# A gated mixture-of-experts feed-forward in a one-core kernel: softplus as one activation, a six-bank order of pieces, and results written in place in PSUM

### What is the reference?

```
def _inl(ctrl, x, v, mu):
    alpha_raw, beta_raw, gate_raw = jnp.split(ctrl, 3, axis=-1)
    alpha, beta, gate = sigmoid(alpha_raw), softplus(beta_raw), sigmoid(gate_raw)
    v_next = alpha * v - beta * (x - mu)
    return x + DT * gate * v_next, v_next

logits = _gelu(xf @ w_r1 + b_r1) @ w_r2 + b_r2
top_p, top_i = jax.lax.top_k(softmax(logits), 2)         # normalised to sum 1
for _ in range(2):
    ctx = concatenate([integrated, v])
    shared = _inl(_gelu(ctx @ w_s1 + b_s1) @ w_s2 + b_s2, integrated, v, mu)
    routed = sum over the two chosen e of top_p[e] *
             _inl(_gelu(ctx @ w1[e] + b1[e]) @ w2[e] + b2[e], integrated, v, mu)
    x_next, v_next = sw * shared + (1 - sw) * routed
    halt = sigmoid(_gelu(x_next @ w_h1 + b_h1) @ w_h2 + b_h2)
    refined = _gelu(x_next @ w_f1 + b_f1) @ w_f2 + b_f2
    integrated = integrated + halt * refined * integration_weight
    v = v_next
```

### What was edited?

Softplus becomes one ACT activation. In iteration 1 gate's tanh is written in place in PSUM, in iteration 2 alpha's tanh and beta's softplus are; DVE reads them there and its instruction frees the bank. One ring of six banks serves hidden layers, beta, gate, alpha, refine and halting, and each engine's order of pieces is written out by hand, pieces of the two halves interleaved. Second-layer weights are read from W in 64-row groups, without the padded copy. Both halves' hidden layers start ahead of the routing weights. Some of the sums over units are made as pair adds on DVE. Top-2 is found by compares and reductions over all tokens at once (in the fourth feed-forward too). Pool's `roots()` goes ahead of `masks(1)`, and the residual of this feed-forward is two adds of 512 columns in place of eight of 128.

```
-            masks(1)
             roots()
+            masks(1)
             root()
...
-            nc.gpsimd.memset(XNF, 0.0).then_inc(s_pad, 1)
-            link(nc.gpsimd.memset(WE2P, 0.0))
-            nc.gpsimd.tensor_copy(WE2P[0:HID1, 0::2, :], pairs[0:HID1, :, :]).then_inc(s_pad, 1)
-            nc.gpsimd.tensor_copy(WE2P[HID1:P, 1::2, :], pairs[HID1:P, 0:NE // 2, :]).then_inc(s_pad, 1)
...
 # ACT
+            def betas(p, es):
+                for e in es:
+                    src = held["beta", p, e] = r6.take(act)
+                    i = 9 * p + UN.index(e) - SP_SLOTS
+                    if i >= 0 and p < NC:
+                        sum1_free(act, i // 9, UN[i % 9])
+                    nc.scalar.activation(SP_OF(p, e) if p < NC else src[:, :], src[:, :], ACT.Softplus,
+                                         bias=be2[:, e, 1:2]).then_inc(s_sp[p], 1)
+            def gates(p, es):
+                for e in es:
+                    src = held["gate", p, e] = r6.take(act)
...
+                    nc.scalar.activation(src[:, :] if p < NC else GT_OF(e), src[:, :], ACT.Tanh,
+                                         bias=BE2H[:, 3 * e + 2:3 * e + 3], scale=0.5).then_inc(s_gt[p], 1)
...
+            hidden(0, (0, 1, 2, 3, 4))
+            hidden(1, (0, 1, 2, 3, 4))
+            act.wait_ge(s_log, 1)
+            nc.scalar.activation(EXPL, LOG, ACT.Exp).then_inc(s_el, 1)
+            betas(0, (NE, 0, 1, 2, 3))
+            gates(0, (NE, 0, 1, 2, 3, 4, 5))
+            betas(0, (4, 5, 6, 7))
+            betas(1, (NE,))
+            gates(0, (6, 7))
+            gates(1, (NE,))
+            betas(1, (0, 1, 2, 3, 4, 5, 6, 7))
+            gates(1, (0, 1, 2, 3))
+            refine(0)
+            halting(0)
...
-            def exponentials(i):
-                for u in range(3 * i, 3 * i + 3):
-                    act.wait_ge(s_mn, u + 1)
-                    nc.scalar.activation(SP_OF(u), SP_OF(u), ACT.Exp).then_inc(s_ex, 1)
...
 # TensorE
+            def control(p, part, es, emptied):
+                for e in es:
+                    j, r = e // 2, HID1 * (e % 2)
+                    f = 3 * D * j + part * D
+                    pe.wait_ge(s_h[p], j + 1)
+                    bk = r6.fill(pe, emptied, nth(e))
+                    nc.tensor.matmul(bk[:, :], w("we2", f, f + D, rows=HID1, row0=r),
+                                     HIDR[r:r + HID1, j, half(p % NC)], start=True, stop=True).then_inc(s_f6, 1)
...
+            hidden(0, (0, 1, 2))
+            router()
+            hidden(0, (3, 4))
+            hidden(1, (0, 1, 2, 3, 4))
+            betas(0, (NE, 0, 1, 2, 3))
+            gates(0, (NE,))
+            weight_rows()
...
 # DVE
-            def clamped(i):
...
-                    nc.vector.tensor_scalar(SP_OF(u), bank[u % 3][:, :], be2[:, u % (NE + 1), 1:2], CLAMP,
-                                            ALU.add, ALU.min).then_inc(s_mn, 1)
-            def softplus(i):
...
-                    nc.vector.scalar_tensor_tensor(SP_OF(u), bank[u % 3][:, :], be2[:, u % (NE + 1), 1:2], SP_OF(u),
-                                                   ALU.add, ALU.max).then_inc(s_bm, 1)
+            def first(p, es):          # iteration 1: softplus * weight
+                        nc.vector.tensor_tensor(sp, sp, wgt[:, :], ALU.mult).then_inc(s_t1[p], 1)
...
+            def second(p, es):         # iteration 1: (tanh + 1) * that, tanh read from PSUM
+                    nc.vector.scalar_tensor_tensor(AT_OF(e), held["gate", p, e][:, :], 1.0, SP_OF(p, e), ALU.add,
+                                                   ALU.mult).then_inc(s_t2[p], 1)
...
+            def pair2(p, e):
+                dve.wait_ge(s_t2[p], nth(e + 1))
+                nc.vector.tensor_tensor(AT_OF(e), AT_OF(e), AT_OF(e + 1), ALU.add).then_inc(s_p2[p], 1)
...
-            for t in range(NT):
-                residual(3, t, rb.take(dve)[:, 0:D])
+            for c in range(NC):
+                src = rb.take(dve)
+                nc.vector.scalar_tensor_tensor(X[:, 4 * c:4 * c + 4, :], src[:, :].rearrange("p (t d) -> p t d", t=4),
+                                               GATE[:, 3:4], X[:, 4 * c:4 * c + 4, :], ALU.mult,
+                                               ALU.add).then_inc(s_eb, 1)
```

More of the change, by code:

```diff
@@ L337, in program @@
         s_sel = sem("s_sel")
[L338 to L344, removed]
+        s_f6 = sem("s_f6")
+        s_h = [sem(f"s_h{p}") for p in range(4)]
+        s_sp = [sem(f"s_sp{p}") for p in range(4)]
+        s_gt = [sem(f"s_gt{p}") for p in range(4)]
+        s_at = {p: sem(f"s_at{p}") for p in (2, 3)}
+        s_rf = [sem(f"s_rf{p}") for p in range(4)]
+        s_hl = [sem(f"s_hl{p}") for p in range(4)]
+        s_tt = {p: sem(f"s_tt{p}") for p in (2, 3)}
+        s_t1 = [sem(f"s_t1{p}") for p in range(4)]
+        s_t2 = [sem(f"s_t2{p}") for p in range(4)]
+        s_p1 = [sem(f"s_p1{p}") for p in range(4)]
+        s_p2 = [sem(f"s_p2{p}") for p in range(4)]
+        s_a1 = [sem(f"s_a1{p}") for p in range(4)]
+        s_a2 = [sem(f"s_a2{p}") for p in range(4)]
         s_pad = sem("s_pad")
@@ L390, in rings, with __init__, fill, take @@
                     Ring((2, 3), s_fk, s_ek), Ring((0, 1), s_fd, s_ed))
[L392 to L399, removed]
+        class Mixed:
+            def __init__(self, banks, full):
+                self.banks, self.full, self.freed, self.n = banks, full, [], 0
+            def fill(self, eng, emptied, value):
+                k = len(self.banks)
+                if len(self.freed) >= k:
+                    eng.wait_ge(*self.freed[-k])
+                self.freed.append((emptied, value))
+                return bank[self.banks[(len(self.freed) - 1) % k]]
+            def take(self, eng):
                 self.n += 1
-                return bank[self.banks[(self.n - 1) % 2]]
+                eng.wait_ge(self.full, self.n)
+                return bank[self.banks[(self.n - 1) % len(self.banks)]]
+        def six_banks():
+            return Mixed((0, 1, 2, 3, 6, 7), s_f6)
         def weight_ring():
-            return WeightRing((4, 5), s_fw, s_t1)
+            return Mixed((4, 5), s_fw)
+        held = {}
+        def sum1_free(eng, p, e):
+            if p < NC:
+                eng.wait_ge(s_t2[p], nth(e))
+            if e - 1 in PAIR1[p]:
+                eng.wait_ge(s_p1[p], PAIR1[p].index(e - 1) + 1)
+            else:
+                eng.wait_ge(s_a1[p], 1 if e == NE else ADDS1[p].index(e) + 1)
+        def sum2_free(eng, p, e):
+            if e - 1 in PAIR2[p]:
+                eng.wait_ge(s_p2[p], PAIR2[p].index(e - 1) + 1)
+            else:
+                eng.wait_ge(s_a2[p], 1 if e == NE else ADDS2[p].index(e) + 1)
         def loop_rings(ra, rb):
@@ L577, in _, with add1 @@
[L577 to L591, removed]
+            def add1(p, e):
+                h, k = half(p % NC), ADDS1[p].index(e)
+                acc = VEL if p < NC else BACC
+                if e in PAIR1[p]:
+                    pool.wait_ge(s_p1[p], PAIR1[p].index(e) + 1)
+                else:
+                    pool.wait_ge(s_t1[p], nth(e))
+                if k >= 1:
+                    pool.wait_ge(s_a1[p], k)
+                nc.gpsimd.tensor_tensor(acc[:, h], SP_OF(p, NE) if k == 0 else acc[:, h], SP_OF(p, e),
+                                        ALU.add).then_inc(s_a1[p], 1)
@@ new lines, in add2 @@
+            def add2(p, e):
+                h, k = half(p % NC), ADDS2[p].index(e)
+                if e in PAIR2[p]:
+                    pool.wait_ge(s_p2[p], PAIR2[p].index(e) + 1)
+                else:
+                    pool.wait_ge(s_t2[p], nth(e))
+                if k >= 1:
+                    pool.wait_ge(s_a2[p], k)
+                nc.gpsimd.tensor_tensor(GACC[:, h], AT_OF(NE) if k == 0 else GACC[:, h], AT_OF(e),
+                                        ALU.add).then_inc(s_a2[p], 1)
@@ new lines, in _ @@
+            add1(0, 0)
+            add1(0, 1)
+            add1(0, 2)
+            add1(0, 3)
+            add2(0, 0)
+            add2(0, 2)
+            add2(0, 3)
+            add1(0, 4)
+            add2(0, 4)
+            add1(0, 6)
+            add1(0, 7)
+            add2(0, 6)
+            add1(1, 2)
+            add1(1, 3)
+            add2(1, 0)
+            add1(1, 0)
+            add2(1, 1)
+            add2(1, 2)
+            add1(1, 4)
+            add2(1, 3)
+            add1(1, 5)
@@ new lines, in _ @@
+            add2(1, 4)
+            add2(1, 6)
+            add1(1, 6)
+            add2(1, 7)
+            add1(2, 0)
+            add2(2, 0)
+            add2(2, 2)
+            add2(2, 3)
+            add1(2, 2)
+            add1(2, 4)
+            add1(2, 5)
+            add2(2, 4)
+            add2(2, 6)
+            add2(2, 7)
+            add2(3, 0)
+            add2(3, 1)
+            add1(2, 6)
+            add1(2, 7)
+            add1(3, 0)
+            add1(3, 1)
+            add2(3, 2)
@@ L592, in _ @@
+            add2(3, 4)
```

(348 more changed lines are left out.)

264 lines of the change are left out of this document (82 added, 182 removed).

### Where does the old version spend its time?

One profiled execution on the slowest core, in us unless ns is written; L12 is line 12 of the kernel. 1 busy time (PEld: TensorE's weight loads), 2 busy tenths in 40 slices (PEclk: granted clock), 3 DMA queues, 4 the chain that ended last, 5 costly groups with the idle time before them and its releaser, 6 DMA issues. The chain is left out here.

```text
span 954.0 us, 14468 instructions
## 1 busy us (share of the span) xinstructions
PE 739.0 (77%) x4720; PEld 415.6 (44%) x4720; DVE 629.7 (66%) x1861; ACT 531.1 (56%) x1376; POOL 211.9 (22%) x161
## 2 busy tenths in 40 slices
PE   4599973399975776877783559995899999969987
PEld 2266652166653222322331236664533666644322
DVE  3699957399963557686786569986532656634543
ACT  2398841198843775775674149882367655522211
POOL 7702004100004345364364630001010000000000
PEclk9699995599995987888896759998899999988999
DMA  7992040420000000000000190000000000000000
GB/s 285 181 345 68 3 67 1 103 31 2 2 2 0 0 1 0 0 1 0 1 0 0 26 173 2 2 3 23 1 0 1 1 1 1 1 0 1 1 0 23
DMA packets 22060, 32.29 MB, mean 34 GB/s; under 512 B 1761, under 2 KB 15713, under 8 KB 21217
## 3 DMA queue, kind: packets, MB, share of 16 engines
q1 hardware_dynamic: 21984, 31.36, 13.1%
HBM read 21.39 MB, written 9.96 MB: 33 GB/s over the span
## 5 line engine op out<-in xcount | busy, mean ns | idle before, releaser
L715 ACT ACTIVATE RING<-RING,NMX 128x256 f32<-128x256 f32 x384 | 190.6, 500 | 54.1 <-DVE NMX L1444 53.5
L1444 DVE CUSTOM_DVE_ANT_0 RING<-bank,ADJM 128x256 f32<-128x256 f32 x384 | 143.4, 413 | 22.7 <-DMA scratch<-RING 21.7
L1018 PE MATMUL bank<-W,RING 128*128 128x128 f32 x768 | 120.3, 281 | 15.7 <-ACT RING L727 14.0
L495 POOL TENSOR_TENSOR small<-small 128x8 f32<-128x8 f32 (+2 forms) x13 | 17.6, 1360 | 463.8 <-DVE small L1335 463.8
L1018 PEld LDWEIGHTS bank<-W,RING 128*128 128x128 f32 x768 | 91.3, 145 | 28.1 <-ACT RING L715 24.5
L998 PE MATMUL bank<-ARENA 128*128 128x256 bf16 x384 | 77.5, 289 | 28.8 <-DMA ARENA<-scratch 23.6
L1456 DVE COPY RING<-bank 128x512 f32<-128x512 f32 x144 | 98.6, 686 | 1.2 <-PE bank L1018 0.8
L857 PE MATMUL bank<-XT,W 128*128 128x512 f32 (+3 forms) x138 | 78.0, 706 | 7.2 <-ACT XT L611 5.1
L857 PE MATMUL bank<-ARENA 128*128 128x512 f32 (+2 forms) x164 | 62.2, 522 | 23.8 <-DVE ARENA L1537 10.2
L857 PE MATMUL bank<-ARENA,W 128*128 128x512 f32 (+4 forms) x104 | 54.4, 648 | 27.7 <-DVE ARENA L1657 10.9
L590 POOL TENSOR_TENSOR ARENA<-ARENA,RING 128x512 f32<-128x512 f32 x38 | 59.8, 1583 | 67.4 <-DVE RING L1627 35.5
(11 more groups left out here) (240 smaller groups left out, 1395.6 us busy)
## 6 DMA issues: line engine op xcount, KB each, us to landing
scratch<-ARENA SPq DMA_DIRECT2D x18, 256.0 KB, 3.1
ARENA<-scratch SPq DMA_DIRECT2D x6, 768.0 KB, 10.6
W<-in_weights SPq DMA_DIRECT2D x1, 2564.0 KB, 21.2
scratch<-RING SPq DMA_DIRECT2D x36, 64.0 KB, 3.2
ARENA<-scratch SPq DMA_DIRECT2D x12, 192.0 KB, 3.7
scratch<-RING SPq DMA_DIRECT2D x18, 128.0 KB, 2.7
ARENA<-scratch SPq DMA_DIRECT2D x6, 384.0 KB, 7.0
W<-in_weights SPq DMA_DIRECT2D x2, 1024.0 KB, 13.8
```

Of the source, the lines that this page charges most:

```text
L715: nc.scalar.activation(P_OF(n)[:, q * S:(q + 1) * S], S_OF(n)[:, q, :], ACT.Exp, bias=NMX[:, 2 * t + q:2 * t + q + 1], scale=-1.0, accum_o ...
L1018: mm = nc.tensor.transpose(bk[:, o:o + P], P_OF(n)[:, i:i + P], ident)
L1444: nc.vector.tensor_tensor_reduce(out=S_OF(n)[:, q, :], in0=SBANK(n)[:, q * S:(q + 1) * S], in1=ADJM[:, b, q, :], scale=-1.0, scalar=BIG, o ...
```

### How fast was the old version?

| what | us |
|---|---|
| median of 3 runs (lowest, highest) | 953.72 (953.38, 954.16) |
| the profiled execution, its own time / its span | 955.74 / 954.0 |
| TensorE busy (matmul) | 739.0 (77%) |
| DVE busy | 629.7 (66%) |
| ACT busy | 531.1 (56%) |
| Pool busy | 211.9 (22%) |
| mean granted TensorE clock | 0.879 of full speed |

### Did it help?

Faster: a run takes 9.6% less time than it did.

The kernel takes 862.21 us (860.82 to 862.45, four runs) against 953.55 us (951.46 to 954.16) before: a ratio of 0.904, 95% interval 0.903 to 0.905, or 91.3 us less. The forecast was 892 us with a range from 870, so the direction was right and the size too small.

The account below looks back on a forecast made before the run. The prediction took TensorE to set the second feed-forward's pace after the change: 60 us less there, 5 from roots before masks, about 1 from residual adds, sum 66, taken as 62, giving 892 us, 8 in 10 between 870 and 918.

Parts of the forecast that it names:

- The limit is the loop of matmul, clamp, exp, log and maximum, by threes: Second feed-forward, about 240 us: no engine fills it; the chain TensorE matmul, DVE clamp, ACT exp and log, DVE max limits.
- TensorE then sets the pace: Second feed-forward after the change: 144 f32 products, 127 us, or 148 us at clock 0.86, plus about 12 us.
- 180 us in place of 240: Length of the second feed-forward, last XT copy to last INT1 update: 60 us less.
- stalls that I couldn't see: Allowance over the whole kernel: gains sum to 66 us, of which only 62 us are taken.
- Only some 20 us of stalls and tail: Second feed-forward: six banks and the early start of the hidden layers leave TensorE only some 20 us.
- ACT 117 us, DVE near 100, Pool near 80 us: Second feed-forward, engine work: ACT 89 us activations plus 28 us table loads; DVE near 100; Pool 51 adds, near 80.
- Roots ahead of masks gives 5 us: Before the second attention, DVE waited 7.19 us for Pool; moving roots first gives 5 us or so less.
- Two wide residual adds save 1 us: Residual of the second feed-forward: two wide adds in place of eight save about 1 us.
- The way to be slower: Second feed-forward: fixed order makes TensorE and ACT alternate, stage 277 us, kernel about 985 us; slower given 0.04.

### Why the forecast had the direction right and the size too small

The main cause of the outcome is the second feed-forward, from the last XT copy to the last write of INT1, which went from 241.4 to 155.6 us: 85.8 of the 91.3 us. In it TensorE's idle time fell from 71.0 to 20.6 us and its busy time from 170.4 to 135.05 us. Three things did that together. With softplus as one activation put into the old order (and the new top-2, which that program needed), the kernel took 924.35 us, 28.6 us less than before in the same series. With all of the change but 128-row second-layer products it took 879.25 us, 45.1 us less again; 7 of these are Pool's reordering ahead of the second attention, and some 38 are all the rest: the order of the pieces, the early start, the ring, the results in place, the pair adds, and the two wide residual adds (1.2 us). With 64-row products in alternating halves it took 862.21 us, the last 17.0 us. These shares depend on their order: the same 64-row products gave 4.4 us in the old order, and softplus put back as exp and log in the new order cost 54.2 us, against the 28.6 us that the single activation gave in the old one. Those two aren't quite the same edit: in the old order the passes of DVE went too, and exp and log had loaded 20 tables where in the new one they loaded 35.

Step by step:

- **"The limit is the loop of matmul, clamp, exp, log and maximum, by threes": right only in part.** With that loop alone taken out, and the order of the units and the banks kept, the kernel lost 28.6 us and its stage took 211.7 us; DVE's largest wait there was still for TensorE (35.3 us). Two thirds of the 91.3 us needed the rest of the change.
- **"TensorE then sets the pace": right; "180 us in place of 240": the term that failed is TensorE's.** I took 144 products at 0.885 us, 148 us at clock 0.86, and 12 us for the rest: 160 us busy. The trace has 135.05 us. The diff has the reason in plain sight: `rows=HID1, row0=r`, with r changing between 0 and 64 from expert to expert. Such products overlap, four in 1.99 us, 0.50 each, and I priced them by a row for 128-row products. With 128 rows put back, TensorE was busy 159.64 us, the forecast's own number, the stage took 172.7 us and the kernel 879.25 us, which lies in the forecast range. That kernel got there at clock 0.93, not at 0.86, and with 13.1 us of idle time, not 20, so part of the agreement is luck. The forecast was 30 us too long: 24.4 us of that lie in the stage, 17 of them by the overlapping halves; 2 us are the roots, and 4 us are what I had taken off the gain for stalls that I couldn't see, and that didn't come.
- **"Only some 20 us of stalls and tail": right.** 155.6 less 135.05 is 20.6 us. TensorE waited 10.9 us in two waits at the turn to the second iteration before, ended by DVE's write of INT1 (L1657); after, 0.8 us. The first second-layer product starts 15.9 us into the stage, where it started 23.6 us in. Before, then after:

```profile
314.55 2.84 PE L1126 MATMUL bank<-ARENA 128*128 128x512 f32 x6 [0.78 <-ACT ARENA L765]
...
299.91 3.70 PE L1280 MATMUL bank<-ARENA,W 64*128 64x512 f32 x12
```

- **"ACT 117 us, DVE near 100, Pool near 80 us": nearly right.** They are busy 111.35, 101.54 and 67.66 us, with the 22 table loads that were counted. Pool came out lower because one of its 51 adds takes 1.31 us in the mean where it took 1.55 to 1.58. DVE's second multiply reads tanh from PSUM in 0.68 us, where with both operands in SBUF it took 1.0 to 1.1 us in the mean beside Pool's adds. Before, then after:

```profile
L1619 DVE SCALAR_TENSOR_TENSOR ARENA<-ARENA,RING 128x512 f32<-128x512 f32 x10 | 10.2, 1015 | 0.6 <-ACT ARENA L805 0.3
L590 POOL TENSOR_TENSOR ARENA<-ARENA,RING 128x512 f32<-128x512 f32 x38 | 59.8, 1583 | 67.4 <-DVE RING L1627 35.5 <-DVE RING L1614 31.9
...
L1809 DVE SCALAR_TENSOR_TENSOR ARENA<-bank,RING 128x512 f32<-128x512 f32 x17 | 11.4, 683 | 4.9 <-ACT bank L883 4.9
L639 POOL TENSOR_TENSOR ARENA<-ARENA 128x512 f32<-128x512 f32 x24 | 31.4, 1307 | 19.8 <-DVE ARENA L1853 9.1 <-DVE ARENA L1830 7.8 <-DVE ARENA L1809 2.0
```

- **"Roots ahead of masks gives 5 us": 7.1 us** at the first score of the second attention (188.60 to 181.52), kept to the start of the stage (6.9 us). The whole wait of 7.19 us was real time; the move wasn't tried alone.
- **"Two wide residual adds save 1 us": 1.2 us.**
- **The way to be slower, TensorE and ACT taking turns, didn't happen.** TensorE is busy 87% of the stage. Cut to four banks, the ring cost 10.6 us (single runs 6.6 to 15.4), so depth is part of the reason.

The waits of the kernel before name what the order removed: DVE and TensorE waiting for each other over three beta banks, and TensorE for the turn of the iteration (305 to 520 us; us in total, times, longest). L1595 is DVE's clamp, L1602 its maximum, L1126 the beta products, L857 most other products.

```profile
DVE RING L1595 <- PE bank L1126: 46.6, 16, 9.2
...
PE bank L1126 <- DVE RING L1602: 15.0, 4, 4.9
...
PE bank L857 <- DVE ARENA L1657: 10.9, 2, 6.4
```

What stays open: how the 38 us split between interleaving the pieces, the early start of the hidden layers, the results in place and the pair adds. Only the ring's depth was tried alone, and no order with other neighbours.

### What carries over to other kernels?

When a matmul's operands change their rows in a diff, price it anew: two f32 products over different halves of the rows cost 1.0 us together here, where two over all rows cost 1.7. Before counting on it, ask whether TensorE is the pace, since the same edit gave 4 us under the old order and 17 us under the new. And forecast the parts of a rebuilt stage in the new order, not in the old: one activation was worth 28.6 us in the old order, where DVE's two passes went with it, and 54.2 us in the new one, where the pair had to run in groups of one or two.

### What did the runs show of the hardware?

- TensorE can be busy without a break and still be granted half its clock. With all second-layer products in rows 0 to 63, its clock fell to 0.50 near 310 us, while it waited 3.04 us for DVE (until 310.19). It was then busy 10.00 of 10 us from 330 to 340 us and again from 340 to 350 us, at 0.50 (1.2 GHz); with 128-row products, which had 0.50 from 310 to 320 us too, it was granted 0.98 from 330 us on, equally busy. The clock of the first came back, to 0.62 from 360 to 370 us and 1.00 after that; the refine products over 128 rows ran from 364.58 us. That the rows in use decide this isn't shown: later in the same kernel, products in rows 0 to 63 ran at full clock (the four at 411.91). Over the stage the mean was 0.82 against 0.93, and the kernel was 16.7 us slower, at nearly the same cost per product at full clock: 0.92 us against 0.94. The first two lines are of the kernel with all products in rows 0 to 63, the third of the one with 128-row products:

```profile
360.00:370.00 10.00, 10.00 (x15) 2.82 (x13) 5.64 (x7) 5.55 (x8) 8.11 (x7) 0.62 0.00 0
...
364.58 4.40 PE L1298 MATMUL bank<-ARENA,W 128*32 128x512 f32 x6
...
375.00 1.88 PE L1281 MATMUL bank<-ARENA,W 128*128 128x512 f32 x4
```

- A product over 64 rows takes as long as one over 128 when its neighbours use the same rows (0.92 us against 0.94), and 0.50 us when they alternate between rows 0 to 63 and 64 to 127, all at full clock.
- Tanh and softplus in place in PSUM took 0.66 us a bank, and 0.69 us when written to SBUF; DVE read either in 0.68 us.
- DVE instructions with both operands in SBUF took 1.0 to 1.17 us in the mean (L1619, L1628 before) beside Pool's adds: single ones 0.68 to 1.75 us, the short ones where DVE had started before Pool's add. With Pool idle one took 0.69 us (L1655 at 530.77, against 1.75 for the same line at 442.58 beside Pool's adds). The Trainium skill, "SBUF — State Buffer", Summary: rules for kernel authors, says that a DVE instruction with two SBUF inputs and a GpSimd (Pool) instruction that reads SBUF hold each other up; the times agree, and so does Pool's add, 1.58 us in the kernel before and 1.31 us in the kernel after, where DVE reads one operand of more of its instructions from PSUM.
